# Two heads' score and context products interleaved on halves of the TensorE array

### Which function is being tuned?

```
h = relu(layernorm(x))
q, k, v = h @ Wq + bq, h @ Wk + bk, h @ Wv + bv        # 6 heads of 64
probs = softmax(q k^T / 8 + where(adj, 0, -9e15))
x = x + (probs v) @ Wf + bf
h = relu(layernorm(x))
f = einsum(h, W)                                      # 12 heads of 32
a = leaky(src(tanh f) + dst(tanh f)^T), masked by adj, softmax
out = x + gate * elu(a f + b) + (1 - gate) * h,   gate = sigmoid(h @ H_w^T + H_b)
```

### What was edited?

Scores and context are made for two units (two heads of one graph) at a time, with the products of the two halves of the array alternating. A step of the loop still stands for one unit, so the pairs' scores stand in even steps and the contexts in odd ones; in an even step the transposes of the pair before stand ahead of the scores. The mask comes first, as one product for both query halves. The first layer gets a fourth bank and the second layer has three; the neighbour rows use bank 5 alone. VectorE and ScalarE work on two units at a time.

```diff
-    layer0 = [(x, n % 3) for n, x in enumerate(layer0)]
+    layer0 = [(x, four[n % 4]) for n, x in enumerate(layer0)]      # four = (0, 1, 2, 4)
+    for i in range(HEADS2 + 1):
+        layer0 += [(("PT", 2 * i - 2 + k), four[2 * ((i - 1) % 2) + k]) for k in range(2) if i > 0]
+        layer0 += [(("S", 2 * i + k), four[2 * (i % 2) + k]) for k in range(2) if i < HEADS2]
...
-    layer1 = [(x, 4 + n % 4) for n, x in enumerate(layer1)]
-    layer1 += [(("SR", n), 4 + (n + 1) % 2) for n in range(UNITS)]
+    layer1 = [(x, 5 + n % 3) for n, x in enumerate(layer1)]
+    layer1 += [(("SR", n), 5) for n in range(UNITS)]
...
-        def scores(n):
-            for q in range(2):
-                t = 2 * g + q
-                o_q = o[:, q * NODES:(q + 1) * NODES]
-                nc.tensor.matmul(o_q, qT[rows, c, seg(t)], kT[rows, c, g * NODES:(g + 1) * NODES], start=True, stop=False)
-                last = nc.tensor.matmul(o_q, ident_b[:, :], mask[:, t, :], start=False, stop=True)
+        def scores(i):
+            for side in range(2):
+                nc.tensor.matmul(o[side][:, :], ident_b[:, :], mask[:, 2 * g:2 * g + 2, :].rearrange("p t k -> p (t k)"),
+                                 start=True, stop=False, skip_group_check=True)
...
+            for q in range(2):
+                for side in range(2):
+                    rows = slice(side * HD, (side + 1) * HD)
+                    last = nc.tensor.matmul(o[side][:, q * NODES:(q + 1) * NODES], qT[rows, c, seg(2 * g + q)],
+                                            kT[rows, c, g * NODES:(g + 1) * NODES], start=False, stop=True,
+                                            skip_group_check=True)
...
             for k in range(2):
-                last = nc.tensor.matmul(ctx[side * HD:(side + 1) * HD, g * NODES:(g + 1) * NODES],
-                                        v_sb[:, 2 * g + k, head * HD:(head + 1) * HD], probsT[:, n % 3, k, :],
-                                        start=k == 0, stop=k == 1)
+                for side in range(2):
+                    head = 2 * c + side
+                    last = nc.tensor.matmul(ctx[side * HD:(side + 1) * HD, g * NODES:(g + 1) * NODES],
+                                            v_sb[:, 2 * g + k, head * HD:(head + 1) * HD],
+                                            probsT[:, (2 * i + side) % 4, k, :], start=k == 0, stop=k == 1,
+                                            skip_group_check=True)
...
         for s in range(STEPS):
-            if p0 is not None and s < UNITS:
-                scores(s)
+            if p0 is not None and s % 2 == 0 and s // 2 < HEADS2:
+                if s > 0:
+                    probs_T(s - 2)
+                    probs_T(s - 1)
+                scores(s // 2)
...
-            if p0 is not None and 0 <= s - 2 < UNITS:
+            if p0 is not None and s == 2 * HEADS2:
                 probs_T(s - 2)
+                probs_T(s - 1)
...
-            if p0 is not None and 0 <= s - 3 < UNITS and s - 3 not in LATER:
-                if s - 4 in LATER:
-                    context(s - 4)
-                context(s - 3)
+            if p0 is not None and s % 2 == 1 and 0 <= s - 3 < UNITS:
+                context((s - 3) // 2)
```

More of the change, by code:

```diff
@@ L55 @@
 HY_STEP = 12
-CONTEXT = (7, 11)
-LATER = (4, 8)
+HEADS2 = UNITS // 2
+CONTEXT = (6, 10, 14)
 NORM = 13
@@ L118, in _banks @@
 def _banks():
+    four = (0, 1, 2, 4)
     layer0 = [("A", c) for c in range(KC)] + PROJECTIONS + [("E", c) for c in range(KC)]
-    for s in range(UNITS + 2):
-        layer0 += [("S", s)] * (s < UNITS) + [("PT", s - 2)] * (s >= 2)
-    layer0 += [("D", t) for t in range(T)]
-    layer0 = [(x, n % 3) for n, x in enumerate(layer0)]
+    layer0 = [(x, four[n % 4]) for n, x in enumerate(layer0)]
+    for i in range(HEADS2 + 1):
+        layer0 += [(("PT", 2 * i - 2 + k), four[2 * ((i - 1) % 2) + k]) for k in range(2) if i > 0]
+        layer0 += [(("S", 2 * i + k), four[2 * (i % 2) + k]) for k in range(2) if i < HEADS2]
+    layer0 += [(("D", t), four[t]) for t in range(T)]
     layer1 = []
@@ L179, in graph_layers @@
     probs = sb("probs", [P, 4, 2, NODES])
-    probsT = sb("probsT", [P, 3, 2, NODES])
+    probsT = sb("probsT", [P, 4, 2, NODES])
     nmax, rsum, rinv = sb("nmax", [P, 4, 2]), sb("rsum", [P, 4, 2]), sb("rinv", [P, 4, 2])
@@ L236, in graph_layers @@
     q_done, k_done, v_done = sig("q_done", KC), sig("k_done", KC), sig("v_done", T)
-    max_done, exp_done, rinv_done = sig("max_done", UNITS), sig("exp_done", 2 * UNITS), sig("rinv_done", UNITS)
+    max_done, exp_done, rinv_done = sig("max_done", UNITS), sig("exp_done", 2 * UNITS), sig("rinv_done", HEADS2)
     pn0_done, pn1_done = sig("pn0_done", UNITS), sig("pn1_done", UNITS)
-    pt_done, pv_done = sig("pt_done", UNITS), sig("pv_done", UNITS)
+    pt_done, pv_done = sig("pt_done", UNITS), sig("pv_done", HEADS2)
     chi_done, clo_done, y_done = sig("chi_done", KC), sig("clo_done", KC), sig("y_done", T)
@@ L351, in s_rows @@
             g, head = gat(n)
+            o = bank_of("SR", n)
             if used_before(p, "SR", n):
                 pe.wait_ge(*reader_done(p, "SR", n))
-            o = bank_of("SR", n)
             for k in range(2):
@@ L389, in gather @@
             last.then_inc(mm_done.sem, 1)
-        def scores(n):
[L393 to L398, removed]
+        def scores(i):
+            c, g = i // 2, i % 2
+            o = [bank_of("S", 2 * i + side) for side in range(2)]
+            for side in range(2):
+                if used_before(p0, "S", 2 * i + side):
+                    pe.wait_ge(*reader_done(p0, "S", 2 * i + side))
+            if i == 0:
+                pe.wait_ge(mask_done.sem, mask_done.upto(p0, 1))
+            for side in range(2):
+                nc.tensor.matmul(o[side][:, :], ident_b[:, :], mask[:, 2 * g:2 * g + 2, :].rearrange("p t k -> p (t k)"),
+                                 start=True, stop=False, skip_group_check=True)
+            if i == 0:
                 pe.wait_ge(q_done.sem, q_done.upto(p0, KC))
                 pe.wait_ge(k_done.sem, k_done.upto(p0, KC))
-                pe.wait_ge(mask_done.sem, mask_done.upto(p0, 1))
             for q in range(2):
-                t = 2 * g + q
-                o_q = o[:, q * NODES:(q + 1) * NODES]
-                nc.tensor.matmul(o_q, qT[rows, c, seg(t)], kT[rows, c, g * NODES:(g + 1) * NODES], start=True, stop=False)
-                last = nc.tensor.matmul(o_q, ident_b[:, :], mask[:, t, :], start=False, stop=True)
-            last.then_inc(use0.sem, 1)
+                for side in range(2):
[3 more added lines that the diff above has]
+                                            skip_group_check=True)
+                    if q == 1:
+                        last.then_inc(use0.sem, 1)
         def probs_T(n):
@@ L419, in probs_T, with context @@
             last.then_inc(use0.sem, 1)
[L421 to L425, removed]
+        def context(i):
+            c, g = i // 2, i % 2
+            pe.wait_ge(pt_done.sem, pt_done.upto(p0, 2 * i + 2))
+            if i == 0:
                 pe.wait_ge(v_done.sem, v_done.upto(p0, T))
-            if n == 0 and due(p0 - 1, KC):
+            if i == 0 and due(p0 - 1, KC):
                 pe.wait_ge(clo_done.sem, clo_done.upto(p0 - 1, KC))
-            if n % 4 == 0 and c > 0:
+            if g == 0 and c > 0:
                 pe.wait_ge(clo_done.sem, clo_done.upto(p0, c))
             for k in range(2):
-                last = nc.tensor.matmul(ctx[side * HD:(side + 1) * HD, g * NODES:(g + 1) * NODES],
-                                        v_sb[:, 2 * g + k, head * HD:(head + 1) * HD], probsT[:, n % 3, k, :],
-                                        start=k == 0, stop=k == 1)
+                for side in range(2):
+                    head = 2 * c + side
[3 more added lines that the diff above has]
+                                            skip_group_check=True)
             last.then_inc(pv_done.sem, 1)
@@ L528, in tensor_body @@
             pe.wait_ge(clo_done.sem, clo_done.upto(p0, KC - 1))
-            for t in range(3):
-                if used_before(p0, "D", t):
-                    pe.wait_ge(*reader_done(p0, "D", t))
+            for t in range(T):
+                pe.wait_ge(*reader_done(p0, "D", t))
                 output(t, range(KC - 1))
@@ L537, in tensor_body @@
             pe.wait_ge(clo_done.sem, clo_done.upto(p0, KC))
-            for t in range(3):
+            for t in range(T):
                 output(t, [KC - 1]).then_inc(use0.sem, 1)
-            for t in range(3, T):
-                pe.wait_ge(*reader_done(p0, "D", t))
-                output(t, range(KC)).then_inc(use0.sem, 1)
     def weights_low(first, end):
@@ L631, in context_low @@
         def context_low(c):
-            dve.wait_ge(pv_done.sem, pv_done.upto(p0, 4 * c + 4))
+            dve.wait_ge(pv_done.sem, pv_done.upto(p0, 2 * c + 2))
             dve.wait_ge(chi_done.sem, chi_done.upto(p0, c + 1))
```

(54 more changed lines are left out.)

### Where does the old version spend its time?

The page is one execution under the profiler, slowest core; times in us unless marked ns, Lnnn a source line. Parts: engine busy times, 40 slices in busy tenths (PEclk is TensorE's granted clock), DMA queues, the critical chain, the costliest instruction groups (busy, mean ns, idle before and its releaser), DMA issues.

```text
span 1851.8 us, 35395 instructions
## 1 busy us (share of the span) xinstructions
PE 1643.0 (89%) x12064; PEld 1213.1 (66%) x12064; DVE 1251.6 (68%) x3112; ACT 932.2 (50%) x2183; POOL 731.1 (39%) x813
## 2 busy tenths in 40 slices
PE   5998999899898998999999899998999899899734
PEld 4575857668586675857667585775857667585634
DVE  3446857668586766857677685766858668675857
ACT  3655454545546455453555546355553645546231
POOL 4123525335243353524335243443615335243344
PEclk9997979979799998979989898997979979898967
DMA  4000100001000010100001000010100001000000
GB/s 137 1 23 1 41 0 22 21 1 40 0 20 20 0 40 0 40 0 19 20 0 40 0 28 11 0 40 0 40 0 20 20 0 40 0 9 12 1 17 18
DMA packets 37645, 34.28 MB, mean 19 GB/s; under 512 B 18400, under 2 KB 37600, under 8 KB 37600
## 3 DMA queue, kind: packets, MB, share of 16 engines
q1 hardware_dynamic: 37600, 33.71, 6.0%
HBM read 21.12 MB, written 12.58 MB: 18 GB/s over the span
## 4 chain that ended last, share of the span: by engine, by line
issue 40%; PE 30%; POOL 16%; DVE 11%; ACT 1%; DMA 1%; POOLq 0%; SPq 0%; DVEq 0%; ACTq 0%
PE bank L405 7%; PE bank L336 5%; PE bank L338 4%; PE bank L337 4%; POOL part L936 3%; POOL hy L991 2%; PE bank L432 2%; POOL X L1000 2%; PE bank L406 2%; POOL G L1008 2%; POOL xb L971 2%; DVE h L625 2%; PE bank L387 2%; PE bank L417 2%; DVE Mp L577 2%
## 5 line engine op out<-in xcount | busy, mean ns | idle before, releaser
L577 DVE SCALAR_TENSOR_TENSOR Mp<-bank,d_neg,adj_n 128x256 bf16<-128x256 f32 x768 | 315.5, 474 | 30.9 <-PE bank L356 30.7
L405 PE MATMUL bank<-kT,qT 64*128 64x256 f32 x768 | 306.3, 483 | 19.1 <-DVE hT_lo L687 19.1
L701 DVE TENSOR_REDUCE nmax<-bank 128x2 f32<-128x512 f32 x192 | 132.2, 688 | 218.9 <-PE bank L406 218.7
L865 ACT ACTIVATE probs<-bank,nmax 128x256 f32<-128x256 f32 x384 | 178.1, 470 | 194.1 <-DVE nmax L701 194.0
L432 PE MATMUL bank<-probsT,v_sb 128*64 128x256 f32 x768 | 205.5, 464 | 51.9 <-DVE hT_lo L635 51.9
L1000 POOL TENSOR_TENSOR X<-G,X 128x792 bf16<-128x792 f32 x64 | 109.3, 1708 | 337.2 <-ACT X L896 337.2
L387 PEld LDWEIGHTS bank<-X,Mp 128*128 128x128 bf16 x4608 | 173.1, 103 | 42.4 <-issue 32.3
L405 PEld LDWEIGHTS bank<-kT,qT 64*128 64x128 f32 x768 | 128.4, 209 | 110.1 <-issue 62.4
L387 PE MATMUL bank<-X,Mp 128*128 128x66 bf16 x4608 | 190.2, 202 | 7.0 <-DVE Mp L577 7.0
L417 PE MATMUL bank<-ident,probs 128*128 128x128 f32 x768 | 147.0, 325 | 51.7 <-ACT probs L865 50.9
L432 PEld LDWEIGHTS bank<-probsT,v_sb 128*64 128x64 f32 x768 | 88.4, 159 | 124.3 <-issue 105.9
(11 more groups left out here) (142 smaller groups left out, 3929.9 us busy)
## 6 DMA issues: line engine op xcount, KB each, us to landing
x_sb<-in_x SPq DMA_DIRECT2D x16, 768.0 KB, 4.7
out<-hy SPq DMA_DIRECT2D x32, 384.0 KB, 2.4
adj_u<-in_adj SPq DMA_DIRECT2D x16, 128.0 KB, 4.5
adjT_u<-in_adjT SPq DMA_DIRECT2D x16, 128.0 KB, 2.5
y<-in_Wq SPq DMA_DIRECT2D x1, 576.0 KB, 6.0
hr<-in_Wk SPq DMA_DIRECT2D x1, 576.0 KB, 9.9
hy<-in_Wv SPq DMA_DIRECT2D x1, 576.0 KB, 9.9
gl<-in_Wf SPq DMA_DIRECT2D x1, 576.0 KB, 10.8
```

The source lines that it names most:

```text
L405: nc.tensor.matmul(o_q, qT[rows, c, seg(t)], kT[rows, c, g * NODES:(g + 1) * NODES], start=True, stop=False)
L577: last = nc.vector.scalar_tensor_tensor(Mp[:, n % 2, k, j, :], o[:, k * NODES:(k + 1) * NODES], d_neg[:, t, head + k:head + k + 1], adj_n[ ...
L701: nc.vector.tensor_reduce(nmax[:, s % 4, :], o[:, :].rearrange("p (q k) -> p q k", q=2), AX.X, ALU.max, negate=True).then_inc(max_done.sem, 1)
L865: nc.scalar.activation(probs[:, s % 4, q, :], o[:, q * NODES:(q + 1) * NODES], ACT.Exp, bias=nmax[:, s % 4, q:q + 1], accum_out=rsum[:, s ...
```

### How fast was the old version?

| quantity | value |
|---|---|
| time, median of 3 runs (lowest, highest) | 1828.19 us (1824.29, 1832.67) |
| span of the profiled execution | 1851.8 us |
| TensorE products (PE) busy | 1643.0 us, 89% of the span |
| VectorE (DVE), ScalarE (ACT), GpSimd (POOL) busy | 68%, 50%, 39% |
| chain that ended last | issue 40%, PE 30%, POOL 16%, DVE 11% |
| score products L405 | 768 records, 306.3 us |
| mask products L406 | 384 records, 116.8 us |
| context products L432 | 768 records, 205.5 us |
| exponential L865, one half unit | 470 ns |
| row maximum L701, one unit | 688 ns |

### What did the forecast say?

TensorE was taken to bound the kernel. Of about 13 us saved per graph pair, softmax chain and lower clock take 6 and the bank 2; 5 are left, times sixteen 80 us: 1750 us, range 1665 to 1840.

### Did it help?

The edit cost 2.1% of the run time.

The changed kernel takes 1868.46 us (median of 4 runs, 1864.90 to 1871.29) and the kernel before 1830.43 us (median of 4, 1824.29 to 1841.60) on the same chip. The ratio is 1.0211, with a 95% interval of 1.0179 to 1.0243. The profiled execution of the changed kernel spans 1867.4 us.

What follows compares the result with a forecast made beforehand.

Steps and rivals of the forecast that it cites:

- The saving on TensorE: Attention steps: overlapping halves shorten a pair's scores from 3.02 to 1.6 us, contexts 2.02 to 1.2; about 211 us.
- the price of the bank: Neighbour rows: with one bank each next row product waits for four VectorE comparisons, 1.65 us; 2 us per graph pair.
- the term for the softmax chain and the low clock: Longer TensorE waits for ScalarE's normalised probabilities, with granted clock 0.50 behind them, take 6 us per graph pair.
- The rival that was named: Halves don't overlap; coupled softmax and single bank add 3 us more per graph pair than saved; 1876 us; slower: 0.18.
- That TensorE bounded the kernel before: Whole kernel before: TensorE sets the time, busy for 89% of the span, hardly a gap in the attention steps.

### Why was the prediction wrong?

**The main cause of the slower kernel is the single PSUM bank of the neighbour rows.** Put into the kernel before by itself it cost 51 us (1881.91 against 1830.78). Giving the rows two banks again in the changed kernel took 76 us off (1868.46 to 1792.12, 2.3% faster than before). With one bank, TensorE can't write the next rows until VectorE has made four comparisons of the last ones (1.65 us). The row product stands ahead of the contexts, projections and gathers in TensorE's program, so all of these wait with it: 141.0 us in the changed kernel's profile, none before.

**The saving on TensorE was sized rightly.** The prediction took the halves of the array to overlap, a pair's scores to shrink from 3.02 to 1.6 us and its contexts from 2.02 to 1.2 us, about 13 us per graph pair. At full clock the scores measured 1.59 us and eight context records 1.08 us. TensorE's busy time fell by 195.5 us, 12.2 per graph pair, with the products that ran at a low clock counted in.

**The step that failed first is the price of the bank**, set at 2 us per graph pair, 32 us in all. It measured 51 us in the old order and 76 us in the new one, 3.2 and 4.8 us per graph pair. The term was read from VectorE's 1.65 us alone, about one such wait per graph pair. The profile shows the wait 100 times, 1.4 us each on average, some six per graph pair. Idle time was not all of it either: with two banks again TensorE idled 34 us less, but was also busy 48 us less with the same products, as the granted clock rose from 0.885 to 0.905. Behind such a wait the clock was 0.51, and in the stretch of the projections 0.94 instead of 1.00.

**The second is the term for the softmax chain and the low clock**, set at 6 us per graph pair. Of 12.2 us saved, 2.4 us were lost on balance (38 us over sixteen), so 14.6 us went; less the bank's 4.8 that leaves 9.8 us. This is a remainder and was not measured by itself. By this account 61 of the 118 us between the forecast gain of 80 and the measured loss of 38 lie here, 44 at the bank and 13 at the saving. The order of transposes and scores is a small part of it: scores first again took 27 us off with one bank, 1.7 us per graph pair, and about 25 us more with two banks. The transposes' wait then shrank from 117.3 to 17.7 us but the contexts' grew from 54.9 to 186.3 us. The profile shows what may lie behind it: ScalarE waits 4.78 us at a second-layer copy for GpSimd's result, and the copies that the contexts need come after it in its program. With two banks and the scores first TensorE is busy 265.5 us less than before, but the time is only 70 us less. That GpSimd's chain holds the rest is read from the traces and was not tried, so the cause of this term stays open.

**The rival that was named came near in time and not in cause.** It gave 1876 us for halves that don't overlap together with dearer waits. The halves overlap; the waits, and the lower clock that came with them, were enough.

**That TensorE bounded the kernel before**, as the prediction held, fits one run and isn't settled by it: with a unit's mask as one product ahead of its scores, which shortens them from 1.51 to 1.38 us, the kernel before took 2.9% less (1798.23 against 1850.45 us on that chip). The shorter scores give only 25 of the 52 us; the granted clock rose too, to 0.924 or more from at most 0.911.

### What carries over to other kernels?

A bank that is given to one stage is taken from another: read what the double buffering there hides, and price its loss at every unit that will wait, with all that stands behind the wait in the program, and not at one operation's duration. A wait can cost twice: here idle time and, behind it, products at half the clock (1.97 against 1.08 us for the same eight records). When a saturated engine gets faster, list the in-order chains of the other engines that it will now wait for; the saved 195.5 us here became idle time. Try the parts of a change by themselves: the mask as one product ahead of the scores gave 2.9%, the bank alone cost 2.4%, and together with the rest they came out as one slower kernel. The pairing of heads, with two banks and the scores first, ended only 17.5 us below the kernel before with the mask first (1780.70 against 1798.23).

### What was unexpected of the hardware?

Products of two heads on the two halves of the array ran side by side even when all products of one head stood ahead of the other's in the program: eight records took 1.14 us in that order and in alternation, and four records of one head alone took 1.13 us. The Trainium skill, "TensorEngine Tiling (Array Packing)", Key Properties, says that different tiles can execute in parallel; these durations agree. In that order the signals that a head's scores are done still stand on the last two of the eight records, in all 96 pairs, so the first head's products didn't end before the second's began. The trace doesn't name the head of the other records, and where between the program and the array the order changed stays open.

Putting the mask ahead of the scores as one product saved only 0.13 us of a unit's 1.51 us, though it leaves one mask product less and two changes less between half and full array.
